# GpSimd makes two of the four low halves of the next input; the third row block's square and root of y move ahead; gate and up open ahead of the turned signs

## The chip, the core and the metric

The kernel runs on one core of one Trainium2 chip. The core has five engines with an instruction queue each, and every queue is worked off in order: TensorE (PE: matrix products into PSUM banks; its weight loads are shown as PEld), VectorE (DVE), ScalarE (ACT), GpSimd (POOL) and SyncE (SP, which issues the DMAs). The engines wait for each other on semaphores. The metric is device time in microseconds (us) of one launch; lower is better.

## What is computed

Two blocks on x of shape (4, 512, 512), each with a time-mixing recurrence and a feed-forward part, cut from the reference to what matters:

```python
def bi_wkv(r, k, v, w, u, time_emb):          # k = v = the side input
    ek = exp(min(k, 30)); ekv = ek * v
    a[t] = a[t-1] * decay + ekv[t]; b[t] = b[t-1] * decay + ek[t]     # forwards and backwards
    num = nf + nb - ekv + exp(min(u + k, 30)) * v
    den = df + db - ek + exp(min(u + k, 30))
    return sigmoid(r) * (num / maximum(den, 1e-8)) * (0.8 + 0.2 * tf)

def ffn0(x):                                   # 512 -> 2 * 1408 -> 512, fp4 weights unpacked
    gate, up = split(x @ w_gu.T)
    y = (silu(gate) * up) @ w_down.T
    return y / sqrt(mean(y * y) + 1e-6)

def ffn1(x):                                   # x: 2048 tokens
    xf = layernorm(x) * gamma + beta
    tile = argmax over 64 tiles of sign(xf) @ tile_signs (best cluster first)
    out[tok, 8 places of the tile] = spline(xf at these places, with the tile's min and max over all tokens)
    return x + out

x = x + ffn0(bi_wkv(x, side, side, ...))
x = x + ffn1(bi_wkv(x, side, side, ...))
```

## The kernel before

There are four batches b of 512 tokens. A batch is worked in two stages. In the **pair stage** PE computes, for each of 11 pairs j of 128 inner channels, the gate product and the up product of the batch's input (L891 to L893). Each is 12 products of 128x512, in four channel groups m of three: high input by high weight, low input by high weight, high input by low weight. A value in 32 bits is carried as a high half in 16 bits (`base_hi`, `h_hi`) and what is left of it (`base_lo`, `h_lo`). The path of a pair is: ScalarE takes the tanh of the gate bank (`gate_tanh`, L825), VectorE multiplies (L1343) and multiplies by up (L1347), ScalarE makes the high half (L843), GpSimd the low half (L561).

In the **row stage** PE multiplies the hidden values by the down weights for each of four row blocks c of 128 tokens (L1000 to L1002). A row block then runs through all engines: ScalarE squares y and sums (`y_squares`, L713 and L715), GpSimd takes the root (`y_root`, L503), VectorE adds the residual (`x1`, L1242), ScalarE takes a tanh (L747), VectorE multiplies by the second block's mixing quotient and sums (L1267; "mixed"), ScalarE takes the mean (L764) and the squared deviations (`deviations`, L697 and L700), GpSimd takes the root of the variance (L516), ScalarE normalises (`normalise`, L724 and L727), GpSimd multiplies by gamma (L525), VectorE adds beta ("shift", L1247), ScalarE takes the signs (L707). The signs are turned by PE (`turn_signs`, L905), copied out of PSUM by ScalarE (`copy_signs`, L787) and multiplied with the tiles' marks by PE (`score`, L914). One PSUM bank holds the turned signs, and one SBUF tile the copied ones, so these steps go one row block after the other. The later steps of row blocks 1 to 3 run on into the next batch's pairs 0 and 1.

Between these lies the recurrence for the next batch and for the second block, in 36 steps k: min and exp of the side input (L1088, L612), the scaled side input (L616), their product on GpSimd (L428), two forward scans (L1102) and two backward scans (L1109) on VectorE, the token's own weight (L625 and L627 on ScalarE, then `own_weight` L1118 on VectorE), three GpSimd products (`seeded`: L435, L437, L439) and a division by polynomial factors (L643, L1142, L1154). Step k of the next batch's first block ends in `gate_input` (L1163): a channel group of the next input. ScalarE rounds it to its high half (`split_base`, L655), and the low half is a subtraction (L1278 on VectorE; GpSimd's L444 does it for the first batch alone).

The order of all this is written out by hand: one program per engine, with tables that say at which pair or row block a step k is scanned, weighed and divided. Four calls named `rows`, one in each engine's program (L511, L717, L1233), set the order inside a row block. A batch's **change-over** is the stretch from row block 1 of the row stage to pair 2 of the next batch; there are three. At the change-over PE's order before is: the last down products, `turn_signs` of row block 0, then gate and up of pair 0 channel group by channel group, then `score` of row block 0 and `turn_signs` of row block 1, then pair 1.

## Time and profile before

| what | value |
| --- | --- |
| median of 3 runs (lowest to highest) | 578.45 us (578.03 to 579.86) |
| the profiled execution's own time | 580.01 us |
| its span in the trace | 577.6 us |
| PE busy | 404.5 us (70%) |
| VectorE busy | 497.4 us (86%) |
| ScalarE busy | 327.7 us (57%) |
| GpSimd busy | 360.9 us (62%) |
| granted TensorE clock, mean | 0.902 of full |

The profile is of one execution. Busy time is the time in which an engine works on an instruction; the time that it waits for a semaphore is idle time, and a row of the timeline tells in square brackets how long its engine had waited and which operation ended that wait. Times in the timeline are microseconds from the start of the span. A granted clock of 1.00 is 2.4 GHz, of 0.50 1.2 GHz; a value between is a mean over the stretch.

### The profile page before, as it was taken

The numbers are of one execution on the slowest core, as the hardware profiler recorded it, in microseconds if no ns is written. First come the engines' busy times: TensorE is split into PE (matmuls) and PEld (weight loads), VectorE is DVE, ScalarE is ACT, GpSimd is POOL, SyncE is SP. The second block draws the span as 40 slices with busy tenths as digits, with TensorE's granted clock in tenths as the row PEclk, the third lists the DMA queues.
The fourth block names the chain that finished last, engine by engine and source line by source line (L and its number), as shares of the span: only waits on it lengthen the run. The fifth ranks groups of instructions, "written<-read, shape, count | busy, mean of one in ns | idle before, by whom it ended". The sixth has DMA issues, their size and how long they took to land.

```text
span 577.6 us, 6137 instructions
## 1 busy us (share of the span) xinstructions
PE 404.5 (70%) x1878; PEld 185.7 (32%) x1878; DVE 497.4 (86%) x712; ACT 327.7 (57%) x628; POOL 360.9 (62%) x299
## 2 busy tenths in 40 slices
PE   0001139687739969979498999794979989997810
PEld 0000014233314434424143444342434433444500
DVE  2989758899999968999999689999987799586797
ACT  3752724555546887545578774447787635457405
POOL 2384695877776765766587467557685755535246
PEclk9999999889869979989889799897999999998555
DMA  7500011000024020001000110000000100130004
GB/s 246 220 18 9 11 54 38 18 18 19 19 78 177 19 74 18 30 8 39 18 18 19 73 39 18 19 18 30 27 1 1 37 0 0 58 131 0 0 1 111
DMA packets 14512, 25.04 MB, mean 43 GB/s; under 512 B 3152, under 2 KB 3344, under 8 KB 14480
## 3 DMA queue, kind: packets, MB, share of 16 engines
q1 hardware_dynamic: 13040, 24.62, 12.1%
q0 software_dynamic: 1440, 0.04, 0.7%
q8 instruction: 14, 0.23, 0.2%
q14 instruction: 18, 0.15, 0.1%
HBM read 20.42 MB, written 4.24 MB: 43 GB/s over the span
## 4 chain that ended last, share of the span: by engine, by line
DVE 40%; PE 20%; issue 18%; ACT 9%; POOL 7%; POOLq 0%; DVEq 0%; ACTq 0%
DVE F L1102 9%; DVE G L1109 6%; PE ps L891 3%; PE ps L893 3%; DVE F L1118 3%; PE ps L892 3%; DVE G L1134 3%; DVE ps L1126 2%; PE ps L1000 2%; PE ps L1001 2%; PE ps L1002 2%; DVE Tg L1343 2%; DVE Tg L1347 2%; DVE xs L1292 2%; ACT Tg L825 2%
## 5 line engine op out<-in xcount | busy, mean ns | idle before, releaser
L891 PE MATMUL ps<-base_hi,wg_hi 128*128 128x512 f16 x352 | 141.0, 401 | 59.1 <-POOL base_lo L444 28.1
L892 PE MATMUL ps<-base_lo,wg_hi 128*128 128x512 f16 x352 | 140.6, 400 | 0.0
L893 PE MATMUL ps<-base_hi,wg_lo 128*128 128x512 f16 x352 | 140.1, 398 | 0.0
L561 POOL TENSOR_TENSOR h_lo<-Tg,h_hi 128x512 f16<-128x512 f32 x44 | 51.8, 1177 | 89.4 <-ACT h_hi L843 89.3
L1000 PE MATMUL ps<-wd_hi,h_hi 128*128 128x512 f16 x176 | 69.5, 395 | 24.5 <-POOL h_lo L561 15.4
L843 ACT ACTIVATE h_hi<-Tg 128x512 f16<-128x512 f32 x44 | 27.7, 628 | 97.4 <-DVE Tg L1347 97.4
L1109 DVE TENSOR_TENSOR_SCAN G<-ps,F 128x512 f32<-128x512 f32 x64 | 78.9, 1275 | 1.1
L891 PEld LDWEIGHTS ps<-base_hi,wg_hi 128*128 128x128 f16 x352 | 35.8, 102 | 110.1 <-POOL base_lo L444 30.8
L1001 PE MATMUL ps<-wd_lo,h_hi 128*128 128x512 bf16 x176 | 69.5, 395 | 0.0
L1002 PE MATMUL ps<-wd_hi,h_lo 128*128 128x512 f16 x176 | 69.1, 393 | 0.0
L428 POOL TENSOR_TENSOR ekv<-E,vs 128x512 f32<-128x512 f32 x32 | 41.3, 1290 | 38.3 <-ACT vs L616 18.3
L1343 DVE SCALAR_TENSOR_TENSOR Tg<-Tg,ps 128x512 f32<-128x512 f32 x44 | 29.7, 674 | 28.1 <-ACT Tg L825 28.1
L893 PEld LDWEIGHTS ps<-base_hi,wg_lo 128*128 128x128 bf16 x352 | 35.9, 102 | 46.3 <-issue 8.4
L892 PEld LDWEIGHTS ps<-base_lo,wg_hi 128*128 128x128 f16 x352 | 35.9, 102 | 41.4 <-issue 6.5
L437 POOL TENSOR_TENSOR EU<-G,F 128x512 f32<-128x512 f32 x32 | 43.5, 1358 | 4.5 <-ACT F L632 4.5
L435 POOL TENSOR_TENSOR G<-G,F 128x512 f32<-128x512 f32 x32 | 43.2, 1349 | 4.7 <-DVE F L1118 4.7
L439 POOL TENSOR_TENSOR G<-G,F 128x512 f32<-128x512 f32 x32 | 41.0, 1280 | 0.0
L1102 DVE TENSOR_TENSOR_SCAN F<-ps,E 128x512 f32<-128x512 f32 x32 | 38.9, 1215 | 1.1 <-ACT E L612 0.8
L1102 DVE TENSOR_TENSOR_SCAN F<-ps,ekv 128x512 f32<-128x512 f32 x32 | 38.3, 1198 | 1.6 <-POOL ekv L428 1.6
L643 ACT ACTIVATE ps<-EU 128x512 f32<-128x512 f32 x32 | 19.1, 595 | 30.1 <-POOL G L439 30.1
L825 ACT ACTIVATE Tg<-ps 128x512 f32<-128x512 f32 x44 | 25.7, 586 | 12.7 <-PE ps L893 12.7
L1000 PEld LDWEIGHTS ps<-wd_hi,h_hi 128*128 128x128 f16 x176 | 17.8, 101 | 46.8 <-POOL h_lo L561 16.4
(169 smaller groups left out, 883.2 us busy)
## 6 DMA issues: line engine op xcount, KB each, us to landing
kbuf<-in_kT SPq DMA_DIRECT2D x32, 256.0 KB, 3.0
xTb<-in_xT SPq DMA_DIRECT2D x4, 1024.0 KB, 5.1
z<-in_x SPq DMA_DIRECT2D x4, 1024.0 KB, 9.8
out<-z SPq DMA_DIRECT2D x16, 256.0 KB, 2.6
h_lo<-in_gu_pack SPq DMA_DIRECT2D x1, 704.0 KB, 6.5
xf<-in_gu_scale SPq DMA_DIRECT2D x1, 704.0 KB, 7.8
z<-in_dn_pack SPq DMA_DIRECT2D x1, 640.0 KB, 11.4
h_hi<-in_dn_scale SPq DMA_DIRECT2D x1, 640.0 KB, 11.9
```

The costliest lines, as they stand in the source:

```text
L428: g.tensor_tensor(ekv[:, :], E[:, :], vs[:, n % 2, :], ALU.mult).then_inc(s["exp_value_ready"], 1)
L435: g.tensor_tensor(G[:, i, 1, :], G[:, i, 1, :], F[:, i, 1, :], ALU.add).then_inc(s["numerator_summed"], 1)
L437: g.tensor_tensor(EU[:, i, :], G[:, i, 0, :], F[:, i, 0, :], ALU.mult).then_inc(s["denominator_seeded"], 1)
L561: g.tensor_tensor(h_lo[:, j, :], Tg[:, j % 2, :], h_hi[:, j, :], ALU.subtract).then_inc(s["hidden_low"], 1)
L891: nc.tensor.matmul(dst, wg_hi[:, m, cols], base_hi[:, m, :], start=(m == 0), stop=False)
L892: nc.tensor.matmul(dst, wg_hi[:, m, cols], base_lo[:, m, :], start=False, stop=False)
L893: return nc.tensor.matmul(dst, wg_lo[:, m, cols], base_hi[:, m, :], start=False, stop=(m == CT - 1))
L1000: nc.tensor.matmul(dst, h_hi[:, j, rows], wd_hi[:, j, :], start=(j == 0), stop=False)
L1001: nc.tensor.matmul(dst, h_hi[:, j, rows], wd_lo[:, j, :], start=False, stop=False)
L1002: last = nc.tensor.matmul(dst, h_lo[:, j, rows], wd_hi[:, j, :], start=False, stop=(j == PAIRS - 1))
L1102: nc.vector.tensor_tensor_scan(F[:, i, dst, :], d.broadcast_to([P, T]), src[:, :], 0.0, ALU.mult, ALU.add).then_inc(s["forward_scanned"], 1)
L1109: nc.vector.tensor_tensor_scan(rev(G[:, i, dst, :]), d.broadcast_to([P, T]), rev(F[:, i, dst, :]), edge_ps[:, dst:dst + 1], ALU.mult, ALU. ...
```

## The change

- GpSimd subtracts the low halves of channel groups 0 and 1 of the next input (after its residual sum of row block 0); VectorE keeps groups 2 and 3, and waits for the earlier ones so that the count on `input_low` stays in order.
- Row block 2: ScalarE squares y ahead of the mean of row block 1, and GpSimd takes the root between two of its products. Row block 3: ScalarE squares y at the start of row block 2 and GpSimd takes the root first in it. ScalarE's deviations and normalisation of row block 1 move behind.
- VectorE runs the two forward scans of the next batch's first step ahead of "mixed" of row block 3, and the shift of row block 1 behind it; the backward scans stay in pair 0.
- ScalarE takes the tanh of pair 0 inside row block 3 instead of behind the first `copy_signs`.
- PE opens pair 0 with gate of groups 0 to 2, then turns the signs of row block 0, then up of groups 0 to 2, then group 3.

```diff
 GpSimd
-            def seeded(k):
+            def seeded(k, between=None):
...
                 g.tensor_tensor(EU[:, i, :], G[:, i, 0, :], F[:, i, 0, :], ALU.mult).then_inc(s["denominator_seeded"], 1)
+                if between is not None:
+                    y_root(between)
                 g.wait_ge(s["numerator_summed"], k + 1)
...
             def rows(t, first=True, second=True, cap=None, weigh=None):
 
                 c, c1 = t % TC, (t - 1) % TC
+                if first and c == TC - 2 and t < NCH - TC:
+                    y_root(t + 1)
...
                     residual(t)
-                    if c + 1 < TC:
-                        y_root(t + 1)
...
-                    seeded(weigh)
-                if first and c < 2 and t < NCH - TC:
+                    seeded(weigh, t + 1 if first and c == 1 and t < NCH - TC else None)
+                if first and c == 0 and t < NCH - TC:
                     y_root(t + 1)
                 if first and (c < 2 or t >= NCH - TC):
                     residual(t)
+                if first and c == 0 and t < NCH - TC:
+                    split_base(t // TC + 1, splits(t // TC, PAIRS))
 ScalarE
                 elif c == TC - 2:
-                    deviations(t - 1)
+                    y_squares(t + 1)
...
                     if not final and c == TC - 2:
                         signs(t - 2)
-                        normalise()
-                        y_squares(t + 1)
+                        deviations(t - 1)
                     elif not final and c == TC - 1:
+                        gate_tanh(b + 1, 0)
                         deviations(t - 1)
                         signs(t - 2)
                         normalise()
+                    if not final and c == 1:
+                        y_squares(t + 1)
...
-                    if not final and c < TC - 2:
+                    if not final and c == 0:
                         y_squares(t + 1)
                     if not final and c == TC - 2:
                         split_base(b + 1, splits(b, PAIRS + c))
+                        normalise()
...
                     copy_signs(TC * (b - 1))
-                gate_tanh(b, 0)
+                else:
+                    gate_tanh(b, 0)
 TensorE
+                        for m in range(CT - 1):
+                            pe.wait_ge(s["input_low"], CT * b + m + 1)
+                            product(0, 0, m)
+                        turn_signs(TC * (b - 1))
                         pe.wait_ge(s["mixed_ready"], TC * b - 1)
-                        for m in range(CT):
-                            pe.wait_ge(s["input_low"], CT * b + m + 1)
-                            for part in range(2):
-                                last = product(0, part, m)
-                                if m == CT - 1:
-                                    last.then_inc(s[("gate_ready", "up_ready")[part]], 1)
+                        for m in range(CT - 1):
+                            product(0, 1, m)
+                        pe.wait_ge(s["input_low"], CT * (b + 1))
+                        product(0, 0, CT - 1).then_inc(s["gate_ready"], 1)
+                        product(0, 1, CT - 1).then_inc(s["up_ready"], 1)
...
-                turn_signs(TC * b)
+                if b == B - 1:
+                    turn_signs(TC * b)
 VectorE (scans(k) is split into forward(k) and backward(k))
+                ahead = early and c == TC - 1
...
-                if third:
+                if ahead:
+                    forward(mixing(t // TC + 1, 0)[0])
+                elif third:
                     shift()
...
                     first_factor(r)
+                    if ahead:
+                        shift()
                 second_factor(r)
                 gate_input(r)
-                if scan is not None:
+                if scan is not None and not first and t % TC == 0:
+                    backward(scan)
+                elif scan is not None:
                     scans(scan)
 
             def split_base(b, ms):
                 for m in ms:
                     v.wait_ge(s["input_high"], CT * b + m + 1)
+                    v.wait_ge(s["input_low"], CT * b + m)
...
-                         middle=lambda: split_base(b + 1, splits(b, PAIRS + c - 1) if 0 < c < TC - 1 else []))
+                         middle=lambda: split_base(b + 1, splits(b, PAIRS + c - 1) if 1 < c < TC - 1 else []))
```

VectorE at row block 3 of the first change-over, before: residual sum (`z`), low half of group 3, shift, "mixed" (`xf,stat`), pair 0, shift, then the first step's scans.

```order
L1242 SCALAR_TENSOR_TENSOR z<-ps,stat,z 128x512 [waits first_rows_loaded,y_root]
L1278 TENSOR_TENSOR base_lo<-xTb,base_hi 128x512 [waits input_high]
L1247 TENSOR_TENSOR xf<-xf,bet 128x512 [waits gamma_applied]
L1267 SCALAR_TENSOR_TENSOR xf,stat<-ps,xf 128x512 [waits quotient_rows,x1_tanh_ready]
L1343 SCALAR_TENSOR_TENSOR Tg<-Tg,ps 128x512 [waits silu_tanh_ready]
L1347 TENSOR_TENSOR Tg<-Tg,ps 128x512 [waits up_ready,silu_ready]
L1247 TENSOR_TENSOR xf<-xf,bet 128x512 [waits gamma_applied]
L1102 SCALAR_TENSOR_TENSOR F<-ps,E 128x512 [waits quotient_ready,exp_ready]
L1102 SCALAR_TENSOR_TENSOR F<-ps,ekv 128x512 [waits exp_value_ready]
```

The same place in the changed program, where the line numbers are its own.

```order
L1263 SCALAR_TENSOR_TENSOR z<-ps,stat,z 128x512 [waits first_rows_loaded,y_root]
L1307 TENSOR_TENSOR base_lo<-xTb,base_hi 128x512 [waits input_low,input_high]
L1118 SCALAR_TENSOR_TENSOR F<-ps,E 128x512 [waits quotient_ready,exp_ready]
L1118 SCALAR_TENSOR_TENSOR F<-ps,ekv 128x512 [waits exp_value_ready]
L1291 SCALAR_TENSOR_TENSOR xf,stat<-ps,xf 128x512 [waits quotient_rows,x1_tanh_ready]
L1268 TENSOR_TENSOR xf<-xf,bet 128x512 [waits gamma_applied]
L1372 SCALAR_TENSOR_TENSOR Tg<-Tg,ps 128x512 [waits silu_tanh_ready]
L1376 TENSOR_TENSOR Tg<-Tg,ps 128x512 [waits up_ready,silu_ready]
L1268 TENSOR_TENSOR xf<-xf,bet 128x512 [waits gamma_applied]
```

The two scans have moved from behind pair 0 to ahead of "mixed" of row block 3, and the first shift from ahead of "mixed" to behind it.

ScalarE from row block 2's end to the first copies of turned signs, before: high half of group 3, quotient row, tanh of row block 3, deviations (two rows), signs, normalise (two rows), mean, copy, tanh of pair 0.

```order
L655 ACTIVATE base_hi<-xTb 128x512 [waits up_ready,input_ready]
L778 ACTIVATE xf<-ps 128x4x2x64 [waits quotient_turned]
L747 ACTIVATE ps<-z 128x512 [waits x1_ready]
L697 ACTIVATE junk,stat<-xf,stat 128x512 [waits mean_ready]
L700 ACTIVATE stat<-stat 128x1 [waits deviations_summed]
L707 ACTIVATE sgn<-xf 128x512 [waits signs_turned,beta_applied]
L724 ACTIVATE stat<-stat 128x1 [waits variance_root]
L727 ACTIVATE xf<-xf,stat 128x512 [waits residual_added,shift_ready]
L764 ACTIVATE stat<-stat 128x1 [waits mixed_ready]
L787 ACTIVATE sgn_turned<-ps 128x512 [waits signs_turned]
L825 ACTIVATE Tg<-ps 128x512 [waits hidden_low,gate_ready]
```

And in the changed program:

```order
L659 ACTIVATE base_hi<-xTb 128x512 [waits up_ready,input_ready]
L738 ACTIVATE stat<-stat 128x1 [waits variance_root]
L741 ACTIVATE xf<-xf,stat 128x512 [waits residual_added,shift_ready]
L795 ACTIVATE xf<-ps 128x4x2x64 [waits quotient_turned]
L761 ACTIVATE ps<-z 128x512 [waits x1_ready]
L729 ACTIVATE Tg<-ps 128x512 [waits hidden_low,gate_ready]
L701 ACTIVATE junk,stat<-xf,stat 128x512 [waits mean_ready]
L704 ACTIVATE stat<-stat 128x1 [waits deviations_summed]
L711 ACTIVATE sgn<-xf 128x512 [waits signs_turned,beta_applied]
```

Between the high half of group 3 and the signs there now stand a normalisation (of row block 1) and the tanh of pair 0 more; behind the signs follow normalise, mean and copy as before.

GpSimd from the residual sum of row block 0 to the roots of row blocks 2 and 3, before: residual, variance root, gamma, exponential's product, the three products of a step, root of y, residual.

```order
L509 TENSOR_TENSOR z<-z,xf 128x512 [waits mixed_ready]
L516 TENSOR_TENSOR stat<-stat,half 128x1 [waits variance_ready]
L525 TENSOR_TENSOR xf<-xf,gam 128x512 [waits normalised]
L428 TENSOR_TENSOR ekv<-E,vs 128x512 [waits forward_scanned,value_scaled,exp_ready]
L435 TENSOR_TENSOR G<-G,F 128x512 [waits backward_scanned,own_value_ready]
L437 TENSOR_TENSOR EU<-G,F 128x512 [waits seed_ready]
L439 TENSOR_TENSOR G<-G,F 128x512 [waits numerator_summed]
L503 TENSOR_TENSOR stat<-stat,half 128x1 [waits y_mean_square]
L509 TENSOR_TENSOR z<-z,xf 128x512 [waits mixed_ready]
```

And in the changed program:

```order
L511 TENSOR_TENSOR z<-z,xf 128x512 [waits mixed_ready]
L452 TENSOR_TENSOR base_lo<-xTb,base_hi 128x512 [waits input_high] x2
L520 TENSOR_TENSOR stat<-stat,half 128x1 [waits variance_ready]
L527 TENSOR_TENSOR xf<-xf,gam 128x512 [waits normalised]
L428 TENSOR_TENSOR ekv<-E,vs 128x512 [waits forward_scanned,value_scaled,exp_ready]
L441 TENSOR_TENSOR G<-G,F 128x512 [waits backward_scanned,own_value_ready]
L443 TENSOR_TENSOR EU<-G,F 128x512 [waits seed_ready]
L434 TENSOR_TENSOR stat<-stat,half 128x1 [waits y_mean_square]
L447 TENSOR_TENSOR G<-G,F 128x512 [waits numerator_summed]
L511 TENSOR_TENSOR z<-z,xf 128x512 [waits mixed_ready]
L434 TENSOR_TENSOR stat<-stat,half 128x1 [waits y_mean_square]
```

The two subtractions stand ahead of the variance root, the root of row block 2 has moved ahead of one product, and the root of row block 3 follows the residual sum.

## Rows read from the trace of the kernel before

**Rows 1.** The page: busy us of each engine (share of the span), instructions

```profile
PE 404.5 (70%) x1878; PEld 185.7 (32%) x1878; DVE 497.4 (86%) x712; ACT 327.7 (57%) x628; POOL 360.9 (62%) x299
```

**Rows 2.** Windows: stretch, us, busy us of PE, PEld, DVE, ACT, POOL, granted clock, DMA

```profile
132.00:138.40 6.40, 5.34 (x24) 2.25 (x24) 5.74 (x11) 3.82 (x6) 3.42 (x3) 1.00 0.00 1
206.50:214.60 8.10, 8.10 (x28) 3.40 (x29) 4.21 (x7) 7.48 (x18) 5.39 (x6) 0.66 0.31 105
229.00:289.00 60.00, 48.45 (x220) 21.30 (x218) 57.57 (x76) 30.70 (x53) 37.55 (x30) 0.93 0.07 23
319.00:327.20 8.20, 8.20 (x30) 3.44 (x31) 4.15 (x7) 7.49 (x18) 5.33 (x6) 0.65 0.30 109
431.20:438.00 6.80, 6.80 (x28) 2.95 (x28) 4.88 (x8) 6.38 (x16) 4.69 (x5) 0.80 0.00 0
```

**Rows 3.** Timeline of VectorE, first change-over: start us, us, engine, line, operation [wait]

```profile
197.21 2.63 DVE L1278 TENSOR_TENSOR base_lo<-xTb,base_hi 128x512 f16<-128x512 f32 x2
...
202.75 0.75 DVE L1242 SCALAR_TENSOR_TENSOR z<-ps,stat,z 128x512 f32<-128x512 f32 x1 [0.23 <-POOL stat L503]
...
204.42 0.68 DVE L1278 TENSOR_TENSOR base_lo<-xTb,base_hi 128x512 f16<-128x512 f32 x1
205.03 0.68 DVE L1267 SCALAR_TENSOR_TENSOR xf<-ps,xf 128x512 f32<-128x512 f32 x1
...
208.95 0.75 DVE L1242 SCALAR_TENSOR_TENSOR z<-ps,stat,z 128x512 f32<-128x512 f32 x1 [1.18 <-POOL stat L503]
209.62 1.09 DVE L1278 TENSOR_TENSOR base_lo<-xTb,base_hi 128x512 f16<-128x512 f32 x1
...
214.80 0.69 DVE L1343 SCALAR_TENSOR_TENSOR Tg<-Tg,ps 128x512 f32<-128x512 f32 x1 [2.89 <-ACT Tg L825]
...
216.73 1.22 DVE L1102 TENSOR_TENSOR_SCAN F<-ps,E 128x512 f32<-128x512 f32 x1
```

**Rows 4.** Timeline of PE: first products after waits, and scores of row block 0

```profile
132.00 0.38 PE L891 MATMUL ps<-base_hi,wg_hi 128*128 128x512 f16 x1 [3.58 <-DVE Tg L1343]
...
206.50 0.61 PE L905 MATMUL ps<-identh,sgn 128*128 128x128 bf16 x4 [4.64 <-ACT sgn L707]
...
214.62 0.28 PE L914 MATMUL ps<-marks,sgn_turned 128*128 128x64 f16 x4
...
438.71 0.29 PE L914 MATMUL ps<-marks,sgn_turned 128*128 128x64 f16 x4 [0.64 <-ACT sgn_turned L787]
```

**Rows 5.** Timeline of ScalarE and VectorE in pairs 1 and 2

```profile
217.99 0.60 ACT L825 ACTIVATE Tg<-ps 128x512 f32<-128x512 f32 x1 [1.99 <-PE ps L893]
...
222.63 0.66 ACT L627 ACTIVATE ps<-ps,kappa 128x512 f32<-128x512 f32 x1
...
223.57 0.74 DVE L1118 SCALAR_TENSOR_TENSOR F<-ps,cap,vs 128x512 f32<-128x512 f32 x1
...
228.34 0.69 DVE L1343 SCALAR_TENSOR_TENSOR Tg<-Tg,ps 128x512 f32<-128x512 f32 x1 [1.37 <-ACT Tg L825]
```

**Rows 6.** GpSimd's own subtraction (L444): duration ns min/median/max, first and last start

```profile
L444 POOL TENSOR_TENSOR base_lo<-xTb,base_hi x4: 1144/1154/1596, 44.1 to 81.7; 128x512 f16<-128x512 f32 x4
```

**Rows 7.** Timeline of GpSimd and ScalarE at the first change-over

```profile
191.16 1.14 ACT L655 ACTIVATE base_hi<-xTb 128x512 f16<-128x512 f32 x2
...
193.31 0.55 POOL L516 TENSOR_TENSOR stat<-stat,half 128x1 f32<-128x1 f32 x1 [1.89 <-ACT stat L700]
...
199.25 1.71 POOL L437 TENSOR_TENSOR EU<-G,F 128x512 f32<-128x512 f32 x1
200.93 1.27 POOL L439 TENSOR_TENSOR G<-G,F 128x512 f32<-128x512 f32 x1
...
208.29 0.61 ACT L655 ACTIVATE base_hi<-xTb 128x512 f16<-128x512 f32 x1
...
211.34 0.63 ACT L707 ACTIVATE sgn<-xf 128x512 bf16<-128x512 f32 x1
...
213.14 0.57 ACT L787 ACTIVATE sgn_turned<-ps 128x512 bf16<-128x512 bf16 x1
```

More of the change, by code:

```diff
@@ L428, in exponentials, with y_root @@
                 g.tensor_tensor(ekv[:, :], E[:, :], vs[:, n % 2, :], ALU.mult).then_inc(s["exp_value_ready"], 1)
-            def seeded(k):
+            def y_root(t):
+                c = t % TC
+                g.wait_ge(s["y_mean_square"], t + 1)
+                g.tensor_tensor(stat[:, RS, c:c + 1], stat[:, SSQEPS, c:c + 1], half[:, :], ALU.pow).then_inc(s["y_root"], 1)
+            def seeded(k, between=None):
                 i = k % 2
@@ L497, in _ @@
             low_product(4)
-            def y_root(t):
-                c = t % TC
-                g.wait_ge(s["y_mean_square"], t + 1)
-                g.tensor_tensor(stat[:, RS, c:c + 1], stat[:, SSQEPS, c:c + 1], half[:, :], ALU.pow).then_inc(s["y_root"], 1)
             def residual(t):
@@ L1090, in scans, with forward @@
             def scans(k):
+                forward(k)
+                backward(k)
+            def forward(k):
                 b, m, l = steps[k]
@@ L1103, in scans, with backward @@
                                                  ALU.mult, ALU.add).then_inc(s["forward_scanned"], 1)
+            def backward(k):
+                b, m, l = steps[k]
+                i = k % 2
+                d = decay_ps[:, (l * CT + m) * B + b:(l * CT + m) * B + b + 1]
                 v.wait_ge(s["forward_scanned"], 2 * k + 2)
```

16 lines of the change are left out of this document (8 added, 8 removed).

## The prediction

> **What bounds the kernel now.** I read the engine totals first: VectorE is busy for 86% of the span [rows 1]. Then I asked the windows where it is not: in the 60 us of pairs behind the second batch's opening it works for 57.57 us [rows 2], so there VectorE sets the pace, and what a change-over wins or loses ahead of it is kept until the next one. The change touches the three change-overs only, so these are where the time is decided. There VectorE's longest wait is 2.89 us, for the tanh of pair 0 [rows 3]. Followed back: that tanh waits for PE's gate products, and PE had stood idle for 4.64 us until the signs of row block 0 were there [rows 4]. The opening that follows runs at a mean granted clock of 0.66, that is partly at 1.2 GHz [rows 2].
>
> Behind pair 0 another chain takes over, and the forecast hangs on it. ScalarE's tanh of pair 1 (217.99) waits 1.99 us for PE [rows 5]. In ScalarE's queue behind this tanh stand the high half of pair 0, the deviations, signs and normalisation of the last row blocks, and the own weight's exponential of the next step, scaled at 222.63 to 223.29. VectorE's own_weight, which needs it, starts at 223.57: 0.28 us later [rows 5]. VectorE's second product of pair 1 stands behind own_weight; ScalarE's high half, signs, exponential, seed and tanh of pair 2 follow it, and VectorE waits 1.37 us for that tanh at 228.34 [rows 5]. So from PE's score of row block 0 (214.62 [rows 4]), which stands ahead of pair 1's gate, to pair 2 the chain is PE, ScalarE, VectorE, ScalarE, with 0.28 us of slack in it.
>
> **The change part by part, at the first change-over.**
>
> Low halves. VectorE loses 2.63 us [rows 3] for two subtractions that take 0.68 us each when alone [rows 3]; they were long because GpSimd's products met them, one of which took 1.71 where its neighbour took 1.27 [rows 7]. GpSimd gets 2 x 1.15 = 2.3 us [rows 6]. The two high halves are there at about 191.75 and 192.3 [rows 7], so GpSimd is done at 191.8 + 2.3 = 194.1. Its variance root, waiting since before, moves from 193.31 [rows 7] to 194.1: 0.8 late. All that is queued behind it (gamma, the exponential's product, the three products) is late by as much, but the products no longer meet VectorE's subtractions (2 x 0.44 saved): the product of 199.25, which ended at 200.96, still ends at 200.96 + 0.8 - 0.88, about 200.85.
>
> Row block 2's root. It stood behind one more product (200.93, 1.27 us) and ended at 202.7, where VectorE waited for it [rows 3]. Now it comes straight behind 200.85 and takes 0.5: 201.35. The residual sum moves from 202.75 to 201.4, a gain of 1.35. Then it collides: VectorE's shift and its low half of group 2 read two SBUF tiles each, as the pair at 197.21 did, and behind the root GpSimd now has a product (to 202.6) and a residual sum. Taken in turn as at 197.21, the shift ends at 202.6 + 0.55 = 203.1, GpSimd's sum at 204.3, the low half at 204.85. "Mixed" of row block 2 starts at 204.8 against 205.03 [rows 3]: of 1.35 only 0.2 is left. If the two don't meet, it is 0.9.
>
> Row block 3's root follows GpSimd's sum and is ready by 204.9, so the wait of 1.18 us ahead of 208.95 [rows 3] goes. gate_input of group 3 ended where that wait began, at 207.77, and ends at 207.55 now; the residual sum follows at once. ScalarE rounds the high half of group 3 at 207.6 against 208.29 [rows 7], and the low half is done at 208.9 against 210.7 [rows 3].
>
> Forward scans. The two of 1.22 us [rows 3] take 2.4 us between this low half and "mixed" of row block 3: that ends at 211.85, about where it did. The shift of row block 1, formerly ahead, now follows: 212.5. ScalarE's signs of row block 1 wait for that shift: 212.55 against 211.34 [rows 7]. ScalarE's own queue gives nearly the same: from that high half to these signs it took 211.34 - 208.29 = 3.05 us [rows 7]; now a normalisation (1.0, most of the 1.8 between the signs and the copy [rows 7]) and the tanh of pair 0 (0.6 [rows 5]) stand between them as well, 207.6 + 4.65 = 212.25. So the first copy of turned signs moves from 213.14 [rows 7] to 214.35 and ends at 214.9.
>
> PE's opening, at 0.22 us a product (24 products in 5.34 us [rows 2]). Gate of groups 0 and 1 runs from 201.9, where the wait of 4.64 began [rows 4], group 2 from 204.9, the turning and up of groups 0 to 2 to 207.8, group 3 from 209.0 to 210.3. The tanh of pair 0 follows the tanh of row block 3: 210.7. VectorE starts pair 0 behind the shift at 212.45 against 214.80 [rows 3]: 2.35 early, with its forward scans done. This is the gain that the edit shows at first sight.
>
> But PE's queue goes on with the score of row block 0, which waits for the copy: 214.95 against 214.62. Pair 1's gate is 0.35 late, less about 0.2 because VectorE now waits for the own weight without a queue of its own: pair 2 comes 0.1 late instead of 2.35 early. The backward scans fill part of the wait. The second change-over has the same order and the same kind of waits: 0.1. At the third the copy already came last, with PE waiting 0.64 us for it at 438.71 [rows 4], so there the copy's 1.2 to 1.3 counts whole, less 0.2: 1.1. Sum: 0.1 + 0.1 + 1.1 = 1.3 us later. Bounds: if "mixed" of row block 2 gains 0.9 each time, everything behind it is 0.7 earlier, 1.3 - 2.1 = -0.8; if one collision more like the shift's comes on top (0.5 each time), 2.8.
>
> TensorE's clock. Between group 3's end (210.3) and the score (214.95) PE now stands idle for 4.65 us, with broken work ahead of it, and what comes next is pair 1's gate, which is on the path. In the trace such waits are followed by half-rate stretches: a stretch's length times (1 - granted clock) is what it lost: 8.10 x 0.34 = 2.75 us after the wait of 4.64, 8.20 x 0.35 = 2.87 and 6.80 x 0.20 = 1.36 at the other two openings, and nothing in the stretch at 132.00 after a wait of 3.58 us [rows 2, 4]. Before, the loss fell in pair 0's opening and is inside the times above. Now it falls into pair 1's gate (12 products), up to 2.6. The mean of the four is 1.75, that of the three openings 2.3; I take 2.0, as the wait is as long as the longest of them. Three times: 6.0 us, bounds 0 and 7.8.
>
> Sum: 1.3 + 6.0 = 7.3 us. Against the profiled execution's own 580.01 us that is 587.3; it ran 1.56 us over the median, so against the median of 578.45 the forecast is 585.75, say **585.7 us**, 1.3% slower. With the bounds of both terms (-0.8 to 2.8 and 0 to 7.8) this case alone reaches from 581 (-0.8, and two openings that pay 1.7 each) to 589.
>
> **The rivals.**
>
> A, faster: VectorE decides. It is the busiest engine, loses 2.63 us of work at this change-over and stands at pair 0 2.35 us earlier. If pair 1 followed at that distance, 3 x 2.35 = 7.05 us would be won: 571.4. The place is the copy of row block 0's signs; it would have to end by 212.6 (214.95 - 2.35), and the high clock to stay. Against it: the ScalarE queue alone puts the copy's end at 214.4 or later, and the 0.28 us of slack [rows 5] say that VectorE was not alone in charge there. It counts as faster as soon as more than 0.6 us of the 2.35 is kept at each of the three.
>
> B, no change: the clock stays high in pair 1's gate, as after the 3.58 us wait at 132.00 [rows 2, 4]. Then only the 1.3 us are left: 579.7. Without the collisions at row block 2 it is -0.8 us, 577.7, no change either.
>
> C, slower still: the opening itself, in four pieces with waits of 1.7, 0.3 and 1.2 us between them, also runs at 1.2 GHz. From 204.9 on, 15 products at 0.43 and the turning at 0.4 end gate of pair 0 at 211.8; its tanh is 1.1 later than 210.7, of which ScalarE had 0.3 to spare ahead of the signs (212.25 against 212.55), and the copy is 0.8 later at each change-over: 7.3 + 2.4 = 9.7 us, 588.2. Against it: each of its waits is under half of the 3.58 that cost nothing at 132.00. The Trainium skill speaks for it: its page "TensorE: Matmul & The Clock Gate", section "HAM oscillation — how this bites in real kernels", tells of a kernel whose bursts of products were shorter than the waits between them and whose bursts all began throttled. By that rule this opening is throttled too and C's sum holds; the trace, with 1.00 at 132.00 after 3.58 us, shows that a single wait need not do it.
>
> **How the numbers follow.** The main case has a chance of 0.52, C 0.14, B 0.17 and A 0.17. A measurement of this kernel tells a change from none at about 0.3%, 1.7 us: below 576.7 is faster, above 580.2 slower. Main and C are slower (0.66), B is the same (0.17), A faster (0.17). The range from 576.0 to 590.0 leaves out most of A (0.14) and what main and C hold above 590 (0.05). The main case's own is 581 to 589.
>
> **What would show it.** In the changed kernel's trace: two GpSimd subtractions at each change-over and about 2.4 to 3 us less of VectorE's; no wait of VectorE ahead of row block 3's residual sum; pair 0's first product about 2.3 us earlier relative to row block 1; the first copy of turned signs about 1.2 us later; a wait of PE of 4 us or more ahead of the score of row block 0, released by that copy; a granted clock well under 1 in pair 1's gate; VectorE waiting between the backward scans and pair 1, and for the own weight. The prediction is wrong if PE goes from pair 0 to the score without that wait, if the clock in pair 1 stays at 1.00, or if VectorE reaches pair 2 earlier than before.

## The result: 1.3% slower

| | before | after |
| --- | --- | --- |
| median (lowest to highest) | 578.97 us (578.03 to 579.86, 4 runs) | 586.60 us (585.80 to 587.44, 4 runs) |
| ratio | | 1.0132, 95% interval 1.0108 to 1.0156 |
| span of the profiled execution | 577.6 us | 584.4 us |

The forecast was 585.7 us. The page's engine totals after the change answer to [rows 1]:

```profile
PE 405.1 (69%) x1866; PEld 185.4 (32%) x1878; DVE 492.8 (84%) x706; ACT 326.6 (56%) x628; POOL 366.4 (63%) x305
```

VectorE works 4.6 us less (497.4 in [rows 1]), and the kernel is slower: its idle time grows by 11.4 us. The windows of after (columns as in [rows 2]) are, for each change-over, the opening and then the stretch from pair 1's first gate product to pair 1's tanh; the third row is a stretch of 60 us in the pair stage:

```profile
201.70:211.60 9.90, 7.42 (x28) 2.82 (x28) 9.41 (x12) 8.06 (x19) 7.27 (x7) 0.83 0.05 11
215.90:220.40 4.50, 4.50 (x17) 1.73 (x15) 3.29 (x4) 0.60 (x2) 0.15 (x1) 0.62 0.01 4
231.50:291.50 60.00, 48.46 (x218) 21.42 (x218) 57.58 (x76) 30.88 (x54) 37.57 (x30) 0.95 0.07 23
315.00:324.80 9.80, 7.69 (x39) 3.36 (x37) 9.01 (x13) 8.05 (x19) 7.56 (x8) 1.00 0.01 2
329.50:334.00 4.50, 4.50 (x17) 1.89 (x16) 3.29 (x4) 0.60 (x1) 0.16 (x1) 0.64 0.00 0
428.60:438.40 9.80, 7.23 (x37) 3.17 (x35) 9.01 (x13) 7.94 (x19) 7.55 (x8) 1.00 0.00 1
443.20:448.90 5.70, 5.70 (x17) 2.25 (x17) 3.29 (x4) 0.65 (x2) 0.10 (x1) 0.51 0.02 3
```

The pair stage is as it was (57.58 us of VectorE in 60, against 57.57). The low clock has moved: the openings, 0.66, 0.65 and 0.80 before [rows 2], now run at 0.83, 1.00 and 1.00, and the stretches behind the score at 0.62, 0.64 and 0.51. Before, the same three stretches had run at the full clock:

```profile
215.20:218.00 2.80, 2.80 (x16) 1.27 (x14) 2.77 (x5) 0.61 (x2) 0.00 (x0) 1.00 0.04 8
327.70:330.60 2.90, 2.90 (x18) 1.36 (x16) 2.87 (x5) 0.66 (x2) 0.00 (x0) 1.00 0.00 1
439.20:442.10 2.90, 2.90 (x17) 1.38 (x16) 2.87 (x4) 0.60 (x2) 0.23 (x1) 1.00 0.02 6
```

What stands between the two is in PE's timeline of after, at the first change-over, then the second and the third:

```profile
205.56 0.39 PE L899 MATMUL ps<-base_hi,wg_hi 128*128 128x512 f16 x1 [2.40 <-DVE base_lo L1307]
...
215.33 0.29 PE L922 MATMUL ps<-marks,sgn_turned 128*128 128x64 f16 x4 [3.80 <-ACT sgn_turned L804]
...
328.95 0.29 PE L922 MATMUL ps<-marks,sgn_turned 128*128 128x64 f16 x4 [4.24 <-ACT sgn_turned L804]
...
442.59 0.40 PE L922 MATMUL ps<-marks,sgn_turned 128*128 128x64 f16 x4 [4.24 <-ACT sgn_turned L804]
442.92 0.23 PE L923 MATMUL ps<-rank_row,ones 1*128 1x64 f16 x1
443.09 0.60 PE L913 MATMUL ps<-identh,sgn 128*128 128x128 bf16 x4
443.48 0.63 PE L899 MATMUL ps<-base_hi,wg_hi 128*128 128x512 f16 x1
443.91 0.63 PE L900 MATMUL ps<-base_lo,wg_hi 128*128 128x512 f16 x1
```

PE did not wait ahead of the score at the first change-over before, and 0.64 us at the third [rows 4]; now it waits 3.80 to 4.24 us, and the copy of row block 0's signs ends it each time. A product that takes 0.63 us runs at 1.2 GHz (granted clock 0.51 at the third), one of 0.38 at 2.4 (1.00 in the stretch at 132.00 [rows 2, 4]). VectorE's timeline of after, first change-over:

```profile
202.08 0.75 DVE L1263 SCALAR_TENSOR_TENSOR z<-ps,stat,z 128x512 f32<-128x512 f32 x1 [0.68 <-POOL stat L434]
202.75 1.08 DVE L1268 TENSOR_TENSOR xf<-xf,bet 128x512 f32<-128x512 f32 x1
203.76 1.75 DVE L1307 TENSOR_TENSOR base_lo<-xTb,base_hi 128x512 f16<-128x512 f32 x1
205.43 0.68 DVE L1291 SCALAR_TENSOR_TENSOR xf<-ps,xf 128x512 f32<-128x512 f32 x1
...
208.10 0.74 DVE L1263 SCALAR_TENSOR_TENSOR z<-ps,stat,z 128x512 f32<-128x512 f32 x1
...
212.92 0.68 DVE L1372 SCALAR_TENSOR_TENSOR Tg<-Tg,ps 128x512 f32<-128x512 f32 x1
...
216.08 0.69 DVE L1268 TENSOR_TENSOR xf<-xf,bet 128x512 f32<-128x512 f32 x1 [1.75 <-POOL xf L527]
...
221.03 0.69 DVE L1372 SCALAR_TENSOR_TENSOR Tg<-Tg,ps 128x512 f32<-128x512 f32 x1 [1.62 <-ACT Tg L729]
...
225.92 0.75 DVE L1139 SCALAR_TENSOR_TENSOR F<-ps,cap,vs 128x512 f32<-128x512 f32 x1 [2.89 <-ACT ps L631]
...
230.69 0.69 DVE L1372 SCALAR_TENSOR_TENSOR Tg<-Tg,ps 128x512 f32<-128x512 f32 x1 [1.37 <-ACT Tg L729]
```

Pair 0 comes at 212.92 instead of 214.80 [rows 3], pair 2 at 230.69 instead of 228.34 [rows 5]; 0.61 us of the difference was there at the change-over's start (x1 of row block 1 at 196.51 against 195.90). What was won at pair 0 is lost in three new waits: 1.75, 1.62 and 2.89 us.

**One table for all kernels.** Each change-over is cut at three rows of the timeline: x1 of row block 1 (VectorE), the score of row block 0 (PE), pair 1's tanh (ScalarE), and pair 2's first product (VectorE). Given are the three distances in us, at the three change-overs; the last column is the sum of all nine.

| kernel | first | second | third | sum |
| --- | --- | --- | --- | --- |
| before | 18.72, 3.37, 10.35 | 19.36, 3.37, 10.34 | 18.38, 3.38, 10.35 | 97.62 |
| after | 18.82, 5.07, 10.29 | 18.83, 5.06, 10.29 | 18.84, 6.26, 10.30 | 103.76 |

The sum grows by 6.14 us, and 0.61 us by which the first change-over starts later makes 6.75 of the 6.8 us between the spans. That 0.61 us is no effect of the change that these runs could show: in the kernels of experiments 3 and 7, which are the kernel before up to that point, the first change-over starts at 196.79 and 197.18, against 195.90. The middle distance, score to tanh, grows by 1.70, 1.69 and 2.88, 6.27 together: that is the whole loss. The first distance changes by +0.10, -0.53 and +0.46, in sum nothing; the last shrinks by 0.05 each time.

### The profile page after: what moved, and what is told of

Same layout as the page of the kernel before. It is cut to its first block, busy times and chain, and to the rows that moved or that the text cites. A ratio compares the mean times of both kernels' runs of the same rounds, so it can differ in the third digit from the quotient of the medians.

```text
span 584.4 us, 6128 instructions
## 1 busy us (share of the span) xinstructions
PE 405.1 (69%) x1866; PEld 185.4 (32%) x1878; DVE 492.8 (84%) x706; ACT 326.6 (56%) x628; POOL 366.4 (63%) x305
## 3 DMA queue, kind: packets, MB, share of 16 engines
HBM read 20.42 MB, written 4.24 MB: 42 GB/s over the span
## 4 chain that ended last, share of the span: by engine, by line
DVE 36%; PE 21%; issue 17%; ACT 12%; POOL 7%; POOLq 0%; DVEq 0%; ACTq 0%
DVE F L1118 8%; DVE G L1130 5%; PE ps L899 3%; PE ps L1013 3%; PE ps L1011 3%; PE ps L900 3%; PE ps L901 3%; PE ps L1012 3%; DVE F L1139 3%; DVE G L1155 2%; DVE Tg L1376 2%; DVE ps L1147 2%; DVE xs L1321 2%; DVE Tg L1372 2%; ACT Tg L729 1%
## 5 line engine op out<-in xcount | busy, mean ns | idle before, releaser
L1012 PE MATMUL ps<-wd_lo,h_hi 128*128 128x512 bf16 x164 | 63.3, 386 | 0.0
L441 POOL TENSOR_TENSOR G<-G,F 128x512 f32<-128x512 f32 x32 | 41.9, 1308 | 4.7 <-DVE F L1139 4.7
L447 POOL TENSOR_TENSOR G<-G,F 128x512 f32<-128x512 f32 x32 | 41.0, 1280 | 0.0
L1376 DVE TENSOR_TENSOR Tg<-Tg,ps 128x512 f32<-128x512 f32 x44 | 30.0, 682 | 3.2 <-PE ps L901 2.5
```

The lines of the kernel that those rows point to most:

```text
L441: g.tensor_tensor(G[:, i, 1, :], G[:, i, 1, :], F[:, i, 1, :], ALU.add).then_inc(s["numerator_summed"], 1)
L1012: nc.tensor.matmul(dst, h_hi[:, j, rows], wd_lo[:, j, :], start=False, stop=False)
L1376: nc.vector.tensor_tensor(Tg[:, j % 2, :], Tg[:, j % 2, :], ffn_bank(j, 1), ALU.mult).then_inc(s["hidden_ready"], 1)
```

## The experiments

Each kernel is compared with runs of the kernel before on the same chip, whose medians were 578.94 to 579.10 us. A ratio stands with its 95% interval.

**1. Fill the hole with products of no use.** Fifteen products into pair 1's gate bank, which its own first product overwrites, behind pair 0's last product:

```diff
                         product(0, 1, CT - 1).then_inc(s["up_ready"], 1)
+                        pe.wait_ge(s["quotient_rows"], TC * b)
+                        for i in range(15):
+                            nc.tensor.matmul(ffn_bank(1, 0), wg_hi[:, 0, 0:P], base_hi[:, 0, :], start=True, stop=True)
```

> The changed kernel with 15 products more at each change-over: PE runs them behind pair 0's last product, into the bank of pair 1's gate, which overwrites them. They fill 3.2 of the 3.8 to 4.2 us that PE waits ahead of the score of row block 0; no other engine's work changes. Theory (TensorE's clock falls in that wait and pair 1's gate pays): the granted clock in pair 1's gate goes from 0.62, 0.64 and 0.51 to about 1, the stretch from the score to the tanh of pair 1 from 5.1, 5.1 and 6.3 us to about 3.4 as in the kernel before, and the time from 586.6 by 1.7 + 1.7 + 2.9 = 6.3 to 580.3. Rival (the later copies of signs and GpSimd's added work cost it; the clock is hidden behind VectorE's backward scans): 586 to 588.

Measured: 580.62 us, ratio 1.0025 (1.0014 to 1.0037), 6.0 us below the changed kernel. The windows around the score, one over the fill and one over pair 1's gate:

```profile
212.00:215.40 3.40, 2.83 (x19) 1.31 (x18) 1.84 (x3) 2.53 (x8) 2.86 (x3) 1.00 0.49 189
215.40:218.30 2.90, 2.90 (x18) 1.37 (x17) 2.64 (x4) 0.64 (x2) 0.19 (x1) 1.00 0.03 6
```

The distances are 18.83, 3.38, 10.29, then 19.18, 3.38, 10.29, then 19.20, 3.38, 10.29; sum 98.22. Score to tanh is back to the 3.38 of before at all three. More work on PE made the kernel faster: the loss is TensorE's clock behind the wait, and with the clock given back the change still brings nothing.

**2. Put useful work into the hole.** The changed kernel with pair 1's twelve gate products ahead of the score:

```diff
                         product(0, 1, CT - 1).then_inc(s["up_ready"], 1)
+                        pe.wait_ge(s["quotient_rows"], TC * b)
+                        for m in range(CT):
+                            last = product(1, 0, m)
+                        last.then_inc(s["gate_ready"], 1)
...
-                        for part in range(2):
+                        for part in range(1 if j == 1 and b > 0 else 0, 2):
```

> The changed kernel, but PE runs pair 1's gate products ahead of the score of row block 0, that is in its wait. Theory (pair 1's tanh is what everything behind the change-over follows, through the own weight's exponential in ScalarE's queue): the tanh of pair 1 no longer waits for PE but stands behind the second copy of signs, 3.7 us earlier than now, and pair 2 moves by as much: 586.6 - 3 x 3.7 = 575.5, faster than the kernel before. Rival (VectorE's backward scans and the gammas on GpSimd hold pair 1 and 2): only what the clock cost comes back, 580.

Measured: 573.92 us, ratio 0.9912 (0.9894 to 0.9929), faster than both kernels. With more runs on another chip:

> The kernel of e2_gate1 once more, with more runs and on the same chip as the next kernel, which alone can tell half a us at a change-over: 573.9 (573 to 574.7).

574.53 us, ratio 0.9918 (0.9902 to 0.9933). The distances are 18.83, 1.28, 10.11, with 19.20 for 18.83 at the second: the score stands where it stood, but the tanh follows it by 1.28 us instead of 5.07. VectorE's wait for the own weight falls from 2.89 to 1.62 us.

**3. The same edit on the kernel before**, behind its own last product of pair 0; nothing of the change is in it.

```diff
                                 if m == CT - 1:
                                     last.then_inc(s[("gate_ready", "up_ready")[part]], 1)
+                        pe.wait_ge(s["quotient_rows"], TC * b)
+                        for m in range(CT):
+                            last = product(1, 0, m)
+                        last.then_inc(s["gate_ready"], 1)
...
-                        for part in range(2):
+                        for part in range(1 if j == 1 and b > 0 else 0, 2):
```

> The kernel before, with pair 1's twelve gate products put ahead of the score of row block 0; nothing else of the change. It separates that edit from the change. The theory that the edit wins only by filling the hole that the change opened expects nothing here: before, TensorE has no wait ahead of the score, gate 1 comes 0.45 us earlier (score and sign turn behind it), and the second copy of signs, which ScalarE runs ahead of pair 1's tanh, 2.6 us later, so tanh 1 is later by up to 2 us on ScalarE. That gives 579 to 583, 580.5 taken. The rival, that a gate ahead of the score is a gain of its own on any row order (since VectorE then starts pair 1 earlier), expects some 1.3 us less at each change-over, 575.

Measured: 580.02 us, ratio 1.0019 (1.0007 to 1.0030): nothing won. In the profiled run the distances are 20.00, 1.27, 10.34, then 20.32, 1.27, 10.33, then 21.58, 1.27, 10.11, in sum 1.1 us less than before; the medians say 0.9 us more, so the trace's gain is not shown. So the gain of experiment 2 is not that edit's alone. At the first change-over pair 0's first product stands 16.43 us behind x1 in experiment 2 and 18.35 us here, since the opening starts late and slow as before, and VectorE goes from pair 0 to pair 1 without a wait for the tanh in both. The edit needs the change to have pair 0 early; the change needs the edit, since alone it opens the hole.

**4. The opening undone.** The changed kernel with PE's opening and the place of pair 0's tanh as before; all of the row stage's change stays. (Of the edit, TensorE's main lines.)

```diff
-                        for m in range(CT - 1):
-                            pe.wait_ge(s["input_low"], CT * b + m + 1)
-                            product(0, 0, m)
-                        turn_signs(TC * (b - 1))
...
+                        for m in range(CT):
+                            pe.wait_ge(s["input_low"], CT * b + m + 1)
+                            for part in range(2):
+                                last = product(0, part, m)
...
```

> The changed kernel with one part undone: PE's opening order and the place of ScalarE's tanh of pair 0 are those of the kernel before (signs turned first, then gate and up group by group); the work that moved to GpSimd, the roots and the scans stay moved. Theory: the low clock falls into the opening again, where the copy of signs is waited for anyway, and pair 1's gate runs at 2.4 GHz: 1.7, 1.7 and 2.9 us less, 580.3. Rival (the moved row work costs it): stays at 585 to 587.

Measured: 585.47 us, ratio 1.0128 (1.0108 to 1.0149), five us above what was expected; single runs lie between 582.28 and 587.21. The distances of the profiled run, which was the fastest, are 18.82, 3.38, 10.31, then 18.82, 4.69, 10.29, then 18.84, 3.37, 10.31. The score stands at 18.82 as in the changed kernel, so it is the copy that sets it, whatever PE's order. Where the opening runs at the full rate, PE is done early and the hole is there again; this is the second change-over:

```profile
327.92 0.39 PE L920 MATMUL ps<-marks,sgn_turned 128*128 128x64 f16 x4 [3.62 <-ACT sgn_turned L803]
328.24 0.23 PE L921 MATMUL ps<-rank_row,ones 1*128 1x64 f16 x1
328.40 0.60 PE L911 MATMUL ps<-identh,sgn 128*128 128x128 bf16 x4
328.80 0.63 PE L897 MATMUL ps<-base_hi,wg_hi 128*128 128x512 f16 x1
```

At the other two the opening was partly at 1.2 GHz, and the waits ahead of the score were 1.48 and 1.91 us. I had expected the slow stretch to go back to the opening every time; in this run it did so at two of three, and the spread of the runs fits a stretch that falls on one side or the other, which one trace cannot show.

**5. The opening alone.** The kernel before with the changed opening and pair 0's tanh inside row block 3; the row stage is otherwise as before.

```diff
 ScalarE
+                        gate_tanh(b + 1, 0)
                         deviations(t - 1)
                         signs(t - 2)
 TensorE
+                        for m in range(CT - 1):
+                            pe.wait_ge(s["input_low"], CT * b + m + 1)
+                            product(0, 0, m)
+                        turn_signs(TC * (b - 1))
                         pe.wait_ge(s["mixed_ready"], TC * b - 1)
...
```

> The kernel before with that one part done alone: PE's opening order and the tanh of pair 0 inside row block 3. Theory: the tanh of pair 0 now holds ScalarE's queue until its gate is there, the first copy of signs ends about 1 to 2 us later, PE waits about 3.6 us ahead of the score and pair 1's gate pays 1.7 or more: 579.0 + 7 to 9 = 586 to 588. Rival (the early opening gives VectorE its 2 us in pair 0 and keeps them): 572 to 575.

Measured: 586.38 us, ratio 1.0144 (1.0091 to 1.0197), with runs at 583.4, 583.6, 589.1 and 589.2. So by the medians each half of the change costs by itself what the whole does. The trace does not show all of it: it is that of the run at 583.6, and two of the four runs are at 589. PE waits 3.35 us ahead of the score at all three change-overs, for the copy as well. Windows around the score in the profiled run, one per change-over:

```profile
212.30:218.50 6.20, 2.85 (x15) 1.49 (x15) 3.45 (x5) 3.72 (x10) 3.04 (x3) 0.76 0.45 168
326.60:332.50 5.90, 2.55 (x20) 1.39 (x20) 3.16 (x5) 3.70 (x10) 3.05 (x3) 1.00 0.46 171
439.20:445.00 5.80, 2.45 (x19) 1.38 (x19) 3.07 (x4) 3.69 (x9) 3.04 (x3) 1.00 0.01 3
```

The wait is the same to the hundredth, and so, within 0.01 us, are the three waits inside the opening ahead of it (1.11, 0.52 and 1.91 us at the first); the clock is not: 0.76, 1.00, 1.00. Its distances are 19.68, 4.87, 10.29, then 19.70, 3.37, 10.11, then 19.69, 3.38, 10.11: here the score itself is late, by 0.96, 0.34 and 1.31 us.

**6. Take the wait away at its source.** The changed kernel with the copy of row block 0's signs put right behind pair 0's tanh in ScalarE's queue, ahead of deviations, signs and normalisation:

```diff
                         gate_tanh(b + 1, 0)
+                        copy_signs(TC * b)
...
-                if b > 0:
-                    copy_signs(TC * (b - 1))
-                else:
+                if b == 0:
                     gate_tanh(b, 0)
```

> The changed kernel with one ScalarE instruction moved: the copy of row block 0's signs, ahead of row block 2's deviations (right behind pair 0's tanh) instead of behind row block 3's mean. It takes the wait ahead of the score away at its source. The theory that the copy's place in ScalarE's queue sets the score, and that the wait lowers the clock, expects the score at about 212.5 us instead of 215.33, TensorE's idle time split in two short waits (0.9 us for the copy, then 1.8 us for row block 1's signs), pair 1's gate at 2.4 GHz and its tanh near 217: 575 (572 to 578). If the two short waits lower the clock as the long one did, 580. If the score is bound by something else, 586.6 as the changed kernel.

Measured: 575.36 us, ratio 0.9929 (0.9910 to 0.9949). PE's timeline around the score:

```profile
212.44 0.29 PE L921 MATMUL ps<-marks,sgn_turned 128*128 128x64 f16 x4 [0.87 <-ACT sgn_turned L805]
...
213.90 0.40 PE L912 MATMUL ps<-identh,sgn 128*128 128x128 bf16 x4 [1.03 <-ACT sgn L711]
```

One ScalarE instruction, moved ahead by 2.9 us, turns the change from 1.3% slower to 0.7% faster. The distances are 15.91, 4.48, 10.11 at the first change-over, the same within 0.01 at the second, and 15.91, 6.09, 10.29 at the third. PE had the same waits of 1.32 and 1.03 us at the second and the third. At the third, seven of pair 1's gate products took 0.63 us, at the second none; windows from the score to pair 1's tanh:

```profile
322.30:326.80 4.50, 3.40 (x22) 1.78 (x23) 2.33 (x6) 3.11 (x9) 3.05 (x3) 1.00 0.37 144
432.20:438.40 6.20, 5.08 (x22) 2.21 (x23) 3.99 (x8) 3.15 (x10) 3.05 (x3) 0.72 0.01 3
```

**7. The other hole.** The kernel before with sixteen products of no use in its own wait of 4.64 us [rows 4], ahead of the turning of row block 0's signs:

```diff
+                        for i in range(16):
+                            nc.tensor.matmul(ffn_bank(0, 0), wg_hi[:, 0, 0:P], wg_hi[:, 0, 0:TC * P], start=True, stop=True)
+                        turn_signs(TC * (b - 1))
                         pe.wait_ge(s["mixed_ready"], TC * b - 1)
...
-                turn_signs(TC * b)
+                if b == B - 1:
+                    turn_signs(TC * b)
```

The turning itself keeps its place in PE's order; only the products come ahead of it.

> The kernel before with 16 products of no use (into pair 0's gate bank, written anew behind them) in TensorE's wait of 4.64 us ahead of row block 0's turn of signs; nothing else is changed. The theory that the wait is what lowers the granted clock expects the opening at 2.4 GHz, so that its 24 products take some 2 us less at the first change-over. What that is worth: the score then waits for the copy of row block 0's signs (213.1 us), and pair 1 starts 0.9 us earlier at the first two change-overs and as before at the third: 577.0 (575.5 to 578.5). The rival, that the opening is slow for what it runs and not for the wait ahead of it, expects 578.9 and rows of 0.63 us.

Measured: 578.03 us, ratio 0.9977 (0.9964 to 0.9989). The opening of the first change-over:

```profile
207.80:213.60 5.80, 5.72 (x28) 2.41 (x28) 4.21 (x7) 5.66 (x14) 3.21 (x5) 1.00 0.06 3
```

At 1.00 instead of 0.66 [rows 2] it takes 5.12 us from its first product to its last instead of 7.50, and the score then waits for the copy, at 17.91, 17.89 and 18.39 us. So in the traces the low clock cost the kernel before only 0.81, 1.47 and 0.00 us, since the copy stood close behind; of these 2.3 us the medians show 1.1. Stretch by stretch, length times (1 - granted clock), the three openings before lost 7.0 us [rows 2] and the three stretches behind the score lose 6.1 us after (4.50 x 0.38 + 4.50 x 0.36 + 5.70 x 0.49). The loss is of one size, though after keeps 1.7 us of it in the first opening (9.90 x 0.17) as well; most of it has a new place, and there nothing covers it.

**8. One step more.** Experiment 2 with ScalarE's tanh of pair 1 ahead of the second copy of signs:

```diff
+                    if b > 0 and j == 0:
+                        gate_tanh(b, 1)
                     if b > 0 and j < TC - 1:
                         copy_signs(TC * (b - 1) + j + 1)
...
-                    if early:
+                    if early and not (b > 0 and j == 0):
                         gate_tanh(b, j + 1)
```

> The changed kernel with pair 1's gate ahead of the score (the edit of e2_gate1), and ScalarE's tanh of pair 1 ahead of the second copy of signs. In e2_gate1 ScalarE waits 0.84 us for the second turn of signs, with the tanh (0.59) behind it, and VectorE has no wait ahead of pair 1 but one of 1.62 us ahead of the own weight. If that last wait is the sum of ScalarE's queue (tanh, high half, row block 1, two exponentials), it shrinks by 0.5 us at each change-over: 573.9 - 1.5 = 572.4. The rival, that pair 1's tanh itself sets the end, expects 1.4 us each, 569.7; and nothing changes (573.9) if the score, which the later copy delays, sets it.

Measured: 573.86 us, ratio 0.9917 (0.9901 to 0.9934), no less than experiment 2. In the trace the wait for the own weight is 1.14 us instead of 1.62, at all three, so the step is there. Again, beside experiment 2 on one chip:

> The kernel of e5_gate1_tanh1 once more, beside the one above. In its trace the three change-overs together are 1.40 us shorter than in that of e2_gate1 (x1 of row block 1 to pair 2: 29.74, 30.10 and 29.78 against 30.22, 30.58 and 30.22 us), but the medians, from different chips and four runs each, are equal. If the trace is the rule, 1.4 us below the kernel above: 572.5. If it was one run among others, no difference that can be measured.

Measured: 572.79 us, ratio 0.9905 (0.9887 to 0.9922) beside 574.53. The medians differ by 1.7 us (1.4 expected), but the two intervals overlap: 0.9% to 1% faster than before is shown, the advantage over experiment 2 in time is not. The traces agree with each other: the three change-overs together take 89.6 us in both of this kernel, 91.0 in both of experiment 2.

## Why the prediction was right, and where it missed

**Time and cause.** 585.7 was forecast as 1.3 us from shifts and 6.0 us from the clock. Measured in the trace: the clock 6.27 us, the shifts -0.13 us (score +0.03, tanh to pair 2 -0.16). So the mechanism is the one told, the clock term was 0.3 too small and the shift term 1.4 too large. The medians differ by 7.6 us and the profiled executions by 7.4: 6.14, the 0.61 of the set-up, and 0.6 outside the span. Neither of the last two is explained by the change. So it is in part luck that 585.7 came as near to 586.6 as it did: what the shifts were forecast to cost and did not, 1.4 us, is about what these two added.

**The row stage.** With 0.61 us taken off every time, GpSimd's root starts at 194.08 (194.1 forecast), x1 of row block 2 at 201.47 (201.4), "mixed" at 204.82 (204.8), x1 of row block 3 at 207.49 without a wait (207.55), signs of row block 1 at 212.43 (212.55), pair 0's tanh at 210.67 (210.7). The collision took what row block 2's root had won, as told. In GpSimd's timeline of after it looks like this, beside VectorE's rows of 202.75 and 203.76 above:

```profile
202.02 1.26 POOL L447 TENSOR_TENSOR G<-G,F 128x512 f32<-128x512 f32 x1
203.25 1.71 POOL L511 TENSOR_TENSOR z<-z,xf 128x512 f32<-128x512 f32 x1
204.92 0.99 POOL L434 TENSOR_TENSOR stat<-stat,half 128x1 f32<-128x1 f32 x1
```

VectorE's shift ends 0.55 us after GpSimd's product (203.28 and 203.83), and its low half 0.55 us after GpSimd's sum (204.96 and 205.51): they go in turn. The Trainium skill, "SBUF — State Buffer", section "Who interferes with whom", states that a VectorE instruction with two SBUF inputs contends with a GpSimd instruction that reads SBUF. The trace agrees: the low half takes 1.75 us here and 0.69 at 208.87, where no such row of GpSimd meets it.

**The low halves.** VectorE was to lose 2.4 to 3 us of work at each change-over. It lost 1.5 (4.6 in all). The grouped rows of its low halves fall from 13.5 us for 12 to 7.3 for 6, 2.1 at each: the sum had counted the two subtractions that leave, but group 2's now takes 1.75 us where it took 0.68 [rows 3], which the collision worked out in the same prediction asks for, while group 3's takes 0.69 instead of 1.09. The shift of 1.08 us is no new loss; the same shift took 1.09 before, at 203.36. What makes up the rest, down to 1.5, is not resolved.

**The step that was mis-sized: 0.1 + 0.1 + 1.1 us for the later score.** I worked out the copy's delay at the first change-over and used it for all. Seen from x1 of row block 1, the copy starts at 17.24, 17.78 and 17.76 us before, and at 18.19, 18.20 and 18.21 after. It is 0.95 late at the first (1.2 forecast), and only 0.45 at the third, where it counts whole: 0.46 instead of 1.1. At the second the kernel before had its score only at 19.36, set by a late opening at the low clock; the copy-bound 18.83 is a gain of 0.53 that I had as a loss of 0.1. Here are the third's copies, of before and then of after:

```profile
438.09 0.57 ACT L787 ACTIVATE sgn_turned<-ps 128x512 bf16<-128x512 bf16 x1
```

```profile
441.96 0.57 ACT L804 ACTIVATE sgn_turned<-ps 128x512 bf16<-128x512 bf16 x1
```

**The clock.** 2.0 us for each change-over was taken from four stretches of the kernel before; 1.70, 1.69 and 2.88 came. At the third, all twelve gate products and the score and turning ahead of them ran at 1.2 GHz, which the bound of 2.6 us had left out. The wait itself was forecast as 4.65 us and is 3.80, 4.24 and 4.24. The trace of before had more rows for this term, and they bear on rival B. Another wait of 3.58 us, at 147.37, stands in it, and two of 3.86 us at 251.80 and 364.35; behind them the clock was low:

```profile
147.37 0.58 PE L891 MATMUL ps<-base_hi,wg_hi 128*128 128x512 f16 x1 [3.58 <-DVE Tg L1343]
```

```profile
147.30:152.00 4.70, 4.63 (x15) 1.79 (x16) 4.67 (x9) 2.88 (x5) 1.66 (x2) 0.65 0.01 3
251.80:256.80 5.00, 5.00 (x16) 1.96 (x17) 4.41 (x8) 2.88 (x5) 2.69 (x3) 0.66 0.00 0
364.30:369.30 5.00, 4.95 (x16) 1.92 (x17) 4.41 (x8) 2.88 (x5) 2.64 (x3) 0.66 0.00 0
```

Length times (1 - granted clock) gives 1.65, 1.70 and 1.70 us. Of PE's ten longest waits between 120 and 460 us (3.46 to 9.07 us), the one at 132.00, on which B and the bound of 0 rest, is the only one with no slow product behind it. That the low clock hangs on the wait is shown by experiments 1 and 7, which fill it with work of no use; that a wait of this length must bring it is not, as experiment 5 shows.

**The rivals.** A (VectorE decides) failed in the changed kernel: VectorE is at pair 0 early and waits for pair 1. Its condition was an earlier copy with the high clock kept. Experiment 6 is that case at the first two change-overs (at the third the clock was 0.72), and experiment 2 meets the same end by another way; both are faster, by 3.7 to 5 us instead of A's 7. B (the clock stays high) is experiment 1's time, 580.6 against 579.7. C (the opening slow as well) holds at the first change-over only in part: 0.83 there, with eight products of some 0.63 us behind the wait of 2.40 at 205.56, 1.00 at the other two, and the score moved by +0.10. The Trainium skill ("TensorE: Matmul & The Clock Gate", section "HAM oscillation — how this bites in real kernels") tells of bursts of products, each shorter than the wait ahead of the next, that began throttled time after time. The trace agrees in part: one of the three openings is slow, two are not, and the stretches behind the waits of 3.80 to 4.24 us are slow all three times (0.62, 0.64 and 0.51).

**What stays open.** Why the same wait lowers the clock in one change-over and not in the next, and where experiments 4 and 5 lose what their traces, of runs below the median, do not show. A half-sized fill was not tried, nor the row stage's parts one by one, nor the collision without its partner.

## What to carry to other kernels

When a change lets an engine finish early, look at what it waits for next: on TensorE a hole of 3.8 to 4.2 us ahead of products on the critical path cost 1.7 to 2.9 us through the slower products behind it, and a hole of 3.5 to 4.6 us ahead of products with slack behind them cost 0 to 1.5. Before giving up a reordering that comes out slower, move into the hole a product that is needed anyway, or move the one small instruction that the engine waits for ahead in its own queue: here that made 1.3% slower into 0.7 to 1% faster. And work out a wait's end at every repetition, not at the first alone, where the rows for it are in the trace.

## What the runs showed of the hardware

- The clock does not follow from the wait alone. Behind three equal waits of 3.35 us the granted clock was 0.76, 1.00 and 1.00 (experiment 5), and two of 1.32 and 1.03 us were followed by products of 0.63 us at one change-over and by none at the one before (experiment 6). In the kernel before, a wait of 3.58 us at 132.00 was followed by 1.00 [rows 2, 4], one of 3.58 us at 147.37 by 0.65.
- Two kernels with waits of up to 3.35 and 3.62 us ahead of pair 1 spread more from run to run: 5.7 us over four runs in experiment 5 and 4.9 over six in experiment 4, against 1.6 over four in the changed kernel (3.80 to 4.24 us) and 0.9 over seven in experiment 1, which has the wait filled. The profiled spans of experiments 1, 4 and 5 lie within 2.6 us (579.1 to 581.7).
- A loss of clock can hide: a slow stretch of 8.10 us at 0.66 [rows 2] was worth 0.81 us at its change-over when the wait ahead of it was filled.
